# The attention terms of an edge tile from one 24-column product, with VectorE adding its three parts

### Which function is being tuned?

```python
def _L0_gnn_ref(h, edge_index, W, b, a_src, a_dst):
    N, IN_DIM, OUT_DIM, HEADS, E = (6250, 256, 256, 4, 100000)
    idx_i, idx_j = (edge_index[0], edge_index[1])
    Wh = (h @ W.T + b).reshape(N, HEADS, HEAD_DIM)
    alpha_src = jnp.einsum('nhd,hd->nh', Wh, a_src)
    alpha_dst = jnp.einsum('nhd,hd->nh', Wh, a_dst)
    e = jax.nn.leaky_relu(alpha_src[idx_i] + alpha_dst[idx_j], NEG_SLOPE)
    m = jax.ops.segment_max(e, idx_i, num_segments=N)
    ex = jnp.exp(e - m[idx_i])
    denom = jax.ops.segment_sum(ex, idx_i, num_segments=N)
    att = ex / denom[idx_i]
    out = jax.ops.segment_sum(att[:, :, None] * Wh[idx_j], idx_i, num_segments=N)
    return out.reshape(N, OUT_DIM)
```

### What was edited?

For a tile, `terms` was three products of 8 columns with the same one-hot weights, added in PSUM. It is now one product of 24 columns, and VectorE adds the three groups of eight at the head of `products` with one reduction from PSUM to PSUM for the four tiles of a group. The reduction waits for the terms as `products` did, and `products` then waits for the reduction. The places in the PSUM bank move to make room.

```diff
--- before.py
+++ after.py
@@ -1553,9 +1553,10 @@
     slot_index = [s[f"index{u}"].bitcast(I32) for u in range(U)]
     z = [s[f"z{o}"] for o in range(2)]
     z3 = [x.rearrange("p (t c) -> p t c", t=TG) for x in z]
-    weight = [m.four[:, (2 + o) * 512 + 64:(2 + o) * 512 + 64 + TG * H].rearrange("p (t h) -> p t h", t=TG) for o in range(2)]
+    weight = [m.four[:, (2 + o) * 512 + 192:(2 + o) * 512 + 192 + TG * H].rearrange("p (t h) -> p t h", t=TG) for o in range(2)]
     acc = m.acc[:, :].rearrange("p (b w) -> p b w", w=GNN.acc)
-    ps_e = [m.four[:, (2 + o) * 512:(2 + o) * 512 + TG * 2 * H].rearrange("p (t c) -> p t c", t=TG) for o in range(2)]
+    ps_parts = [m.four[:, (2 + o) * 512:(2 + o) * 512 + TG * 6 * H].rearrange("p (t w) -> p t w", t=TG) for o in range(2)]
+    ps_e = [m.four[:, (2 + o) * 512 + 128:(2 + o) * 512 + 128 + TG * 2 * H].rearrange("p (t c) -> p t c", t=TG) for o in range(2)]
 
     ps_sum = [[m.ps[2 * o + j % 2][:, j // 2 * g.acc:(j // 2 + 1) * g.acc] for j in range(g.j)] for o in range(2)]
 
@@ -1564,7 +1565,7 @@
         "one_hot_ready", "one_hot_t_ready", "terms_at_edges", "z_ready"))
     lanes_in = [n(f"lanes_in{u}") for u in range(U)]
     weight_ready, messages_ready, summed, added = (n(x) for x in ("weight_ready", "messages_ready", "summed", "added"))
-    start_step = n("start_step")
+    start_step, terms_joined = n("start_step"), n("terms_joined")
     windows_in, offsets_in = [n(f"window_in{t}") for t in range(TG)], n("offsets_in")
     apart_ready = n("apart_ready")
     source_ready, fetched, moved = n("source_one_hot_ready"), n("fetched"), n("fetched_rows_moved")
@@ -1699,9 +1700,11 @@
 
             o = u % 2
             eng.wait_ge(terms_at_edges, k + 1)
+            eng.tensor_reduce(ps_e[o], ps_parts[o].rearrange("p t (c w) -> p t w c", c=3), AX.X, ALU.add).then_inc(terms_joined, 1)
             if u >= U - BY_PE:
                 eng.wait_ge(moved, (arrivals - 1) * BY_PE + u - (U - BY_PE) + 1)
             eng.wait_ge(gathered[u], arrivals * (16 * len(by_pool(u))))
+            eng.wait_ge(terms_joined, k + 1)
             eng.tensor_tensor(z3[o], rows[u][:, :, g.acc + H:], ps_e[o], ALU.mult).then_inc(z_ready, 1)
 
         def messages(k, u):
@@ -1759,10 +1762,8 @@
                 eng.wait_ge(messages_ready, k - 1)
             for t in range(TG):
                 b = block_of(word, u, t // g.tp)
-                for c in range(3):
-                    last = nc.tensor.matmul(ps_e[o][:, t, :], one_hot_t[o][:, t, :],
-                                            m.terms[:, bass.ds(b, 1), c, :].rearrange("p o w -> p (o w)"),
-                                            start=c == 0, stop=c == 2)
+                last = nc.tensor.matmul(ps_parts[o][:, t, :], one_hot_t[o][:, t, :],
+                                        m.terms[:, bass.ds(b, 1), :, :].rearrange("p o c w -> p (o c w)"), start=True, stop=True)
             last.then_inc(terms_at_edges, 1)
 
         def fetch(i, t):
```

### What does the profiler show before the change?

The page is one execution under the profiler, slowest core; times in us unless marked ns, Lnnn a source line. Parts: engine busy times, 40 slices in busy tenths (PEclk is TensorE's granted clock), DMA queues, the critical chain, the costliest instruction groups (busy, mean ns, idle before and its releaser), DMA issues. The chain is left out here.

```text
span 4040.8 us, 87134 instructions
## 1 busy us (share of the span) xinstructions
PE 3407.9 (84%) x20840; PEld 2650.4 (66%) x20841; DVE 2675.9 (66%) x6527; ACT 1545.5 (38%) x4391; POOL 2141.8 (53%) x2264
## 2 busy tenths in 40 slices
PE   2977757739999889999999999975699999999984
PEld 2766646627777767777777777765576777777773
DVE  8988888966666766666666666656454554455547
ACT  5433312235555555555555555546111111111103
POOL 0000000027777777777777777750477777777770
PEclk7988879869988998898988989985799999999967
DMA  3110121137777777777777777781233333343338
GB/s 120 60 36 34 34 75 61 42 81 216 218 214 215 224 226 213 215 216 216 217 212 217 219 217 217 216 159 52 42 67 65 66 67 64 65 67 66 65 50 319
DMA packets 343830, 550.20 MB, mean 136 GB/s; under 512 B 73016, under 2 KB 242959, under 8 KB 343552
## 3 DMA queue, kind: packets, MB, share of 16 engines
q1 hardware_dynamic: 220706, 310.36, 25.6%
q0 software_dynamic: 94192, 208.34, 21.7%
q10 hardware_dynamic: 28782, 29.85, 2.6%
HBM read 492.68 MB, written 55.65 MB: 136 GB/s over the span
## 5 line engine op out<-in xcount | busy, mean ns | idle before, releaser
L1606 POOL DMA_INDIRECT slots<-gnn_table,slots x1391 | 1326.5, 954 | 533.9 <-issue 340.5
L1389 POOL DMA_INDIRECT slots<-ffn_table,slots x848 | 801.7, 945 | 418.0 <-issue 235.7
L1782 PE MATMUL bank<-slots 128*128 128x260 f32 x3424 | 985.2, 438 | 1.5 <-DVE slots L1714 1.5
L1661 ACT ACTIVATE slots<-iota_n,weights 128x128 f32<-128x128 f32 x1712 | 546.8, 390 | 786.1 <-PE bank L1782 785.8
L1782 PEld LDWEIGHTS bank<-slots 128*128 128x128 f32 x3424 | 702.9, 216 | 111.0 <-issue 1.9
L1722 DVE TENSOR_TENSOR acc<-acc,bank 128x260 f32 x856 | 361.6, 422 | 314.2 <-PE bank L1782 210.3
L1714 DVE TENSOR_TENSOR slots<-slots,four_banks 128x1040 f32<-128x1040 f32 x428 | 529.3, 1237 | 14.7
L1775 PE MATMUL four_banks<-weights 128*128 128x272 f32 x1926 | 508.9, 401 | 7.1 <-ACT slots L1670 6.6
L1763 PEld LDWEIGHTS four_banks<-terms,slots 128*128 128x128 bf16 x5136 | 252.5, 97 | 358.7 <-issue 283.7
L1763 PE MATMUL four_banks<-terms,slots 128*128 x5136 | 309.3, 170 | 206.7 <-DVE slots L1714 189.8
L1775 PEld LDWEIGHTS four_banks<-weights 128*128 128x128 f32 x1926 | 378.6, 197 | 86.2 <-ACT slots L1670 5.2
(11 more groups left out here) (358 smaller groups left out, 4092.0 us busy)
## 6 DMA issues: line engine op xcount, KB each, us to landing
weights<-gnn_table SPq DMA_DIRECT2D x321, 408.0 KB
slots<-gnn_lanes SPq DMA_DIRECT2D x428, 128.0 KB
slots<-ffn_lanes SPq DMA_DIRECT2D x212, 128.0 KB, 3.0
expert_rows<-slots SPq DMA_DIRECT2D x48, 512.0 KB
slots<-gnn_table,slots POOLq DMA_INDIRECT x1391
wide<-expert_rows SPq DMA_DIRECT2D x8, 2048.0 KB, 14.3
slots<-ffn_table,slots POOLq DMA_INDIRECT x848
weights<-gnn_offsets SPq DMA_DIRECT2D x107, 96.0 KB, 3.8
```

Source lines behind the costliest of these rows:

```text
L1389: eng.indirect_dma_start(out=rows[u][:, t, :], out_offset=None, in_=m.table[g], in_offset=bass.IndirectOffsetOnAxis(ap=slot_index[u][:, t: ...
L1606: eng.indirect_dma_start(out=rows[u][:, t, :], out_offset=None, in_=m.table[g], in_offset=bass.IndirectOffsetOnAxis(ap=slot_index[u][:, t: ...
L1661: ins = eng.activation(one_hot[u][:, t, :], m.iota_n[:, :], ACT.Square, scale=-1.0, bias=lane[:, bass.ds(k * TG + t, 1)])
L1782: last = nc.tensor.matmul(ps_sum[u % 2][t // g.tp], one_hot[u][:, t, :], rows[u][:, t, 0:g.acc], start=t % g.tp == 0, stop=t % g.tp == g.t ...
```

### How long did it take before?

| what | value |
|---|---|
| median of three runs | 4050.85 us (4045.24 to 4051.55) |
| the profiled execution, its own time | 4042.61 us |
| its span | 4040.8 us |
| granted TensorE clock, mean of the span | 0.885 |
| PE busy in the span | 3407.9 us (84%) |
| DVE busy | 2675.9 us (66%) |
| POOL busy | 2141.8 us (53%) |
| L1763 (terms) PE, 5136 products | 309.3 us, mean 170 ns |
| L1782 (sums) PE, 3424 products | 985.2 us, mean 438 ns |
| L1714 (messages) DVE, 428 | 529.3 us, mean 1237 ns |
| L1606 (gathers) POOL, 1391 | 1326.5 us, mean 954 ns |

### Faster or slower?

Change in run time: -1.7%.

The changed kernel took 3978.69 us, the median of four runs (3974.01 to 3985.93), against 4050.38 us before: a ratio of 0.9828, with an interval of 0.9813 to 0.9843. The profiled execution had a span of 3983.3 us and a granted clock of 0.891. The span's gain of 57.5 us is under that of the medians, 71.7 us, since the profiled execution is the slowest of the four. The gathers, from the start of the first to that of the last, took 1770.7 us (882.3 to 2653.0) in place of 1836.0 us (880.8 to 2716.8), 65.3 us less: the whole gain lies in the loop.

A forecast was written before the change was run, and what follows sets the result against it. TensorE and VectorE bound the 17.06 us trip in turn; 0.8 us net would give 16.2 us, but gathers hold it at 16.5 to 16.6 us: half a microsecond in 107 trips, 58 us less, 3993 us (3965 to 4040 us).

The forecast's parts named there:

- The path: Loop trip of 17.06 us: TensorE and VectorE bound it in turn, GpSimd's thirteen gathers close behind at 16.25 us.
- a saving of 0.8 us net in every trip: Loop trip: 1.1 us saved by TensorE's shorter terms, less VectorE's one reduction on the path, giving 16.2 us before the gathers' limit.
- What the terms save: TensorE's terms: about 0.3 us in each of two backlogged groups, 0.5 us after its wait, 1.1 us a trip.
- What the reduction costs: VectorE's reduction of 96 elements a group: 0.25 to 0.3 us with its wait, only that at u = 0 on the path.
- the gathers' hold: GpSimd's thirteen gathers stop the loop trip short of 16.2 us, at 16.5 to 16.6 us.
- The way to the other side: TensorE, idle longer, at lower clock in a second group each trip: 0.6 us more, about 4115 us; slower: 0.10.

### Why was the prediction right?

The forecast was 3993 us, in a range from 3965 to 4040 us, and faster; the kernel took 3978.7 us.

**The main cause.** In the loop TensorE and VectorE hold each other up in turn, and TensorE's attention terms lie on that ring. With VectorE's reduction in place, it is the eight weight loads and products fewer in a group that shorten the ring: with the old twelve products put back, and the reduction kept, the kernel took 4052.9 us, as long as before. The path was thus read rightly, and the gathers stand at its end as forecast: thirteen at 1.26 us each take 16.38 us, and the mean trip went from 17.00 us to 16.37 us. With the reduction taken out the kernel stayed at 3978.1 us, and with TensorE's clock held up by filling products at 3982.7 us; in both VectorE waits for gathered rows, 178.8 us and 69.9 us in 1600 us, against 8.1 us in the changed kernel.

**Which trips gained.** The forecast has a saving of 0.8 us net in every trip, cut short by the gathers. No kind of trip shows it. Slow trips, in which the sums after TensorE's wait run at the lower clock for a time (a granted clock of 0.90 over such a trip, 1.00 over one at the full clock), went from 17.17 us to 16.68 us in the mean, 0.49 us. Trips at the full clock took 15.7 us at their shortest before, and half of them take 15.7 to 15.8 us now, so nothing is gained there. The rest is that slow trips became fewer, 60 of 100 in place of 85; the others, some of them held by the gathers, took 16.09 us in the mean before and take 15.92 us now. From these counts and means, an estimate: of the 0.63 us by which the mean trip fell, some 0.36 us come from shorter slow trips and 0.23 us from fewer of them. That the clock would hold in more trips was not forecast, and why it did no run shows; that the time came within 14 us of the forecast is to that extent luck.

**What the terms save.** Forecast 0.3 us in each of two groups where TensorE has work waiting, and 0.5 us in the one after its wait, 1.1 us in all. The trace has 0.19 us twice (0.50 to 0.31 us) and 0.52 us, 0.9 us; with the old products beside the reduction, trips at the full clock took 0.9 to 1.0 us more. The 0.50 us did not shrink to a third because 0.22 us of them pass until the first product begins, with twelve products and with four; the other 0.28 us became 0.09 us. The products became three times as wide and take hardly longer for it. The Trainium skill, "VectorE: DVE Perf Modes", section "The TRN2 errata", gives a product max(60, 6 + columns) cycles, by which 8 columns and 24 cost the same. The trace agrees as far as it can tell them apart: a product has a mean of 170 ns with 8 columns and 177 ns with 24, pipelined ends included.

**What the reduction costs.** Forecast 0.25 to 0.3 us, and only one of the four in a trip on the path, because elsewhere VectorE waits for TensorE. It took 0.26 us and held VectorE's next step, the products with the far rows, back by 0.36 us. With the old products, slow trips took 17.61 us in place of 17.17 us, 0.44 us, about one reduction, as forecast; trips at the full clock took 16.7 us in place of 15.7 us, 1.0 us, as much as nearly three reductions. So the forecast of one held in slow trips alone. Over all trips with the old products the reduction cost nothing that can be measured (1.0005, 0.9993 to 1.0016), since only 41 of 100 trips were slow there, for a reason that was not found.

**The term that was mis-sized** was the gathers' hold, "16.5 to 16.6 us". It came from a stretch of the kernel before that ran at a granted clock of 0.96 and passed 197 gathers in 250 us, and that still held four slow trips of 17.1 us, in which the gathers wait for the sums. Without such waits thirteen gathers take 16.38 us. That is 0.12 to 0.22 us in 107 trips, 13 to 24 us, and covers the 14 us between forecast and time.

**The way to the other side** was that TensorE, idle longer, would run at its lower clock in a second group of each trip. The contrary happened: its loads' idle time there grew (2.07 us before, 2.31 us after, in one trip of each), but groups whose sums' loads took over 2.2 us fell from 74 of 353 to 34 of 366 between 1000 and 2500 us (with 22 more above 1.7 us), and the granted clock rose from 0.91 to 0.94. The forecast did not see that the lower clock was already a main cost of the kernel before. Seven filling products in its wait, with nothing made shorter, brought it to 3980.0 us as well: keeping the clock up is worth as much there as the change, and the two do not add, because the gathers stop both.

**Two limits at one place.** The forecast had the gathers as the end of the gain. They are one end of two. With one of the thirteen gathers replaced by a plain load of the table's first rows from another queue the changed kernel took 3979.5 us, no less, since the ring with its slow sums needs 16.42 us a trip by itself; with TensorE's wait filled as well it took 3926.7 us, 15.96 us a trip.

### What carries over to other kernels?

A step of many small products with the same weights cost here by its count of loads and products, and one product of three times the width took about as long as each of the three (177 ns and 170 ns). Whether that pays when another engine has to add the parts depends on whether that engine waits there anyhow: in the slow trips, where VectorE's adds waited for TensorE's sums (187.0 us in 1600 us of the kernel before), the change saved 0.49 us net, and at the full clock the additions cost the 0.9 to 1.0 us that the fewer products saved. Before such a gain is summed up, work out the pace of every engine that could hold the loop next, from its busy time and its least gap, not from a stretch that still has waits in it. And where an engine's clock falls in a wait of each trip, a run with filling work in that wait tells what the clock costs.

### What was not expected of the hardware?

In this loop a wait of TensorE of about 2 us in each trip of 17 us (2.07 us of idle time of its loads in one trip of the kernel before) was followed, in nearly every trip, by sums whose loads took about 3.0 us, against 1.61 us elsewhere: the lower of two clock levels. The Trainium skill, "TensorE: Matmul & The Clock Gate", section "What's actually happening", has just two levels, 1.2 and 2.4 GHz; the rows agree, with 3.03 us against 1.61 us for the same eight loads and values between them where the clock changed on the way (2.73 us). In the changed kernel the sums were slow after such a wait in some trips and not in others, with the same instructions: after 2.31 us of idle time in a trip of 16.76 us they were, after 2.12 us in one of 15.86 us they were not. What decides it no run shows. Seven small products of constants in the wait, 14 loads in the trace and 1.75 us, all but ended it: slow sums were left in 4 of 367 groups of the kernel before and in none of the changed kernel, and the granted clock stood at 0.99 and 1.00.
